# Cross-attention values once per pair, as two 64-row products on separate halves of the array

**Profile.** The page is one execution under the profiler, slowest core; times in us unless marked ns, Lnnn a source line. Parts: engine busy times, 40 slices in busy tenths (PEclk is TensorE's granted clock), DMA queues, the critical chain, the costliest instruction groups (busy, mean ns, idle before and its releaser), DMA issues.

```text
span 1807.7 us, 32021 instructions
## 1 busy us (share of the span) xinstructions
PE 1746.5 (97%) x10933; PEld 1238.5 (69%) x11048; DVE 1410.3 (78%) x4581; ACT 1126.1 (62%) x2570; POOL 271.6 (15%) x429
## 2 busy tenths in 40 slices
PE   9999999888999999999999999999999999989997
PEld 4444445666887787777777787787778778755554
DVE  1243526689889887888888888888888888879996
ACT  1141415476777776677777667767767766557776
POOL 0000000211111111111111111111111112101111
PEclk9999999999999999999999999999999999999999
DMA  7000000111212120121112112111210112000000
GB/s 268 24 1 24 0 1 25 36 36 37 84 59 81 62 96 5 51 73 36 32 42 73 38 36 73 36 43 30 75 41 19 61 54 84 13 1 19 24 24 30
DMA packets 45599, 83.35 MB, mean 46 GB/s; under 512 B 3584, under 2 KB 22528, under 8 KB 45056
## 3 DMA queue, kind: packets, MB, share of 16 engines
q1 hardware_dynamic: 45440, 81.31, 13.7%
HBM read 69.77 MB, written 10.49 MB: 44 GB/s over the span
## 4 chain that ended last, share of the span: by engine, by line
PE 72%; DVE 11%; issue 9%; ACT 5%; POOL 2%; DMA 0%; POOLq 0%; ACTq 0%
PE bank L536 16%; PE bank L592 10%; PE bank L634 8%; PE bank L680 5%; PE bank L612 4%; PE bank L716 3%; PE bank L410 3%; PE bank L496 3%; PE bank L470 3%; PE bank L458 3%; PE bank L488 3%; PE bank L598 3%; PE bank L571 3%; PE bank L437 2%; PE bank L565 1%
## 5 line engine op out<-in xcount | busy, mean ns | idle before, releaser
L978 ACT ACTIVATE pr<-bank,nmx 128x512 f32<-128x512 f32 x256 | 174.6, 690 | 137.1 <-DVE nmx L1354 135.8
L536 PE MATMUL bank<-wqs,XQ 128*128 128x256 f16 x2048 | 245.1, 273 | 4.7 <-DVE x L1239 4.7
L592 PE MATMUL bank<-prT,KV 128*128 128x256 f32 x1024 | 243.4, 381 | 0.0
L634 PE MATMUL bank<-kT,qT 128*128 128x512 f32 x512 | 240.9, 593 | 0.9 <-issue 0.9
L536 PEld LDWEIGHTS bank<-wqs,XQ 128*128 128x128 bf16 x2048 | 197.0, 98 | 43.3 <-DVE x L1239 11.8
L592 PEld LDWEIGHTS bank<-prT,KV 128*128 128x128 f32 x1024 | 190.3, 191 | 50.4 <-issue 22.0
L1524 POOL TENSOR_TENSOR rdev<-gvar,cst 128x7 f32<-128x7 f32 x128 | 191.2, 1493 | 10.0
L1522 POOL TENSOR_TENSOR gvar<-mvB,geps 128x7 f32<-128x7 f32 x128 | 29.2, 228 | 1075.3 <-DVE mvB L1199 1068.3
L966 ACT ACTIVATE yb<-bank,rsT 128x128 bf16<-128x128 f32 x512 | 147.0, 378 | 57.0 <-PE bank L598 57.0
L1354 DVE TENSOR_REDUCE nmx<-bank 128x1 f32<-128x512 f32 x256 | 166.5, 680 | 6.2 <-PE bank L634 3.8
L680 PE MATMUL bank<-identf,pr 128*128 128x128 f32 x1024 | 151.5, 276 | 18.8 <-DVE pr L1219 18.2
(11 more groups left out here) (179 smaller groups left out, 3202.1 us busy)
## 6 DMA issues: line engine op xcount, KB each, us to landing
wa<-in_wgu SPq DMA_DIRECT2D x32, 512.0 KB, 3.7
wst<-in_wcat SPq DMA_DIRECT2D x21, 512.0 KB, 4.1
wpst<-in_wproj SPq DMA_DIRECT2D x8, 1024.0 KB, 6.4
wa<-in_wdn SPq DMA_DIRECT2D x16, 512.0 KB, 3.7
xT<-in_xT SPq DMA_DIRECT2D x4, 1024.0 KB, 6.9
wkx<-in_wkvx SPq DMA_DIRECT2D x8, 512.0 KB, 4.9
tern_gu<-wa SPq DMA_DIRECT2D x16, 256.0 KB, 2.0
wgu<-tern_gu SPq DMA_DIRECT2D x2, 2048.0 KB, 7.3
```

The source lines that it names most:

```text
L536: ins = mm(dst, XQ[:, b, c, k, j * P:(j + 1) * P], w, start=(k == 0 and m == 0), stop=(k == KT - 1 and m == 1))
L592: mm(OB[:, 0:2 * P], KV[:, n % 2, t, P:2 * P], prT[:, st % 2, t, :, :].rearrange("p h s -> p (h s)"), start=(t == 0), stop=(t == ST - 1))
L634: mm(SB_[h][:], qT[:, h, st * P:(st + 1) * P], kT[:, :], start=True, stop=True).then_inc(s["scores_made"], 1)
L978: act_f(pr[:, h, :], SB_[h][:], ACT.Exp, bias=nmx[:, st, h:h + 1], accum_out=su[:, st, h:h + 1]).then_inc(s["exp_done"], 1)
```

**Starting point.**

| | before |
|---|---|
| time, median of 3 | 1812.97 us |
| the profiled execution's own time | 1810.02 us |
| its span | 1807.7 us |
| TensorE (PE) busy | 1746.5 us, 97% |
| VectorE (DVE) busy | 1410.3 us, 78% |
| ScalarE (ACT) busy | 1126.1 us, 62% |
| chain that ended last | PE 72%, DVE 11%, issue 9%, ACT 5% |
| 400 to 1600 us of the span | PE busy 1166.16 us of 1200, DVE 1056.84, ACT 840.06 |

**Task.**

```python
# 8 groups, 2 heads per group, head size 128, 512 rows, 64 context rows
core = _gqa(q, k, v).reshape(b, s, nh * d)       # softmax(q k^T / sqrt(128)) v
kvx = jnp.einsum('bsi,oi->bso', cond, w_kv_x)
kx, vx = jnp.split(kvx, 2, axis=-1)
xout = _gqa(qx, kx, vx).reshape(b, s, nh * d)    # over 64 context rows
cat = jnp.concatenate([core, xout], axis=-1)
catq = _div_clamp_fp8(cat, proj_smooth)
return jnp.einsum('bsi,oi->bso', catq, wproj) * (proj_in_scale * proj_w_scale)
```

**Modification.** The products of the cross-attention values leave `av` and are made once per pair, in tile 1 after `av(T - 1)`: for each head one product of 64 rows and 512 columns, the first from partitions 0 to 63 into bank T0, the second from partitions 64 to 127 into bank T1. `VB` has no zero halves any more. ScalarE writes both to `yb` in one instruction per head (`cross_out`), and `yb` holds four tiles instead of two. The transposes of `pr` in tile 1, which use the same banks, wait for these.

```diff
-        yb = sb(ctx, "yb", [P, 2, D], BF16)
+        yb = sb(ctx, "yb", [P, ST, D], BF16)
-        VB = sb(stB, "VB", [P, 4, 256])
+        VB = sb(stB, "VB", [P, 4, P])
...
             def av(T):
                 for t in range(ST):
-                    mm(OB[:, 0:2 * P], KV[:, n % 2, t, P:2 * P], prT[:, st % 2, t, :, :].rearrange("p h s -> p (h s)"),
+                    ins = mm(OB[:, 0:2 * P], KV[:, n % 2, t, P:2 * P], prT[:, st % 2, t, :, :].rearrange("p h s -> p (h s)"),
                        start=(t == 0), stop=(t == ST - 1))
-                if st == 0:
-                    pe.wait_ge(s["pxt_out"], n + 1)
-                    pe.wait_ge(s["vx_copied"], 32 * (n // 2) + 32)
+                ins.then_inc(s["av_made"], 1)
+
+            def cross_av(n):
+                pe.wait_ge(s["pxt_out"], n + 1)
+                pe.wait_ge(s["vx_copied"], 32 * (n // 2) + 32)
+                pe.wait_ge(s["pt_out"], 2 * (4 * n + 1))
                 for h in range(2):
-                    ins = mm(OB[:, (2 + h) * P:(3 + h) * P], VB[:, n % 4, h * P:(h + 1) * P], pxT[:, st, :], start=True, stop=True)
-                ins.then_inc(s["av_made"], 1)
+                    lo = h * SC
+                    mm(TB_[h][:, :], VB[lo:lo + SC, n % 4, :], pxT[lo:lo + SC, :, :].rearrange("p t s -> p (t s)"),
+                       start=True, stop=True).then_inc(s["cross_made"], 1)
...
                     if T:
                         av(T - 1)
+                    if st == 1:
+                        if T in XTURN:
+                            pe.wait_ge(s["xA_out"], 4 * (KT * (NB - 1) + XTURN[T] + 1))
+                        cross_av(n)
...
                         pe.wait_ge(s["pr_scaled"], 2 * T + h + 1)
-                        if st == 1 and h == 0:
-                            pe.wait_ge(s["pxt_out"], n + 1)
+                        if st == 1:
+                            pe.wait_ge(s["cross_out"], 2 * n + h + 1)
...
             def ob_out(T):
                 act.wait_ge(s["av_made"], T + 1)
-                if T >= 2:
-                    act.wait_ge(s["cq_ready"], T - 1)
-                for c in range(4):
-                    ins = act_f(yb[:, T % 2, c * P:(c + 1) * P], OB[:, c * P:(c + 1) * P], ACT.Copy, scale=rsT[:, T // 16, c:c + 1])
+                if T >= ST:
+                    act.wait_ge(s["cq_ready"], T - ST + 1)
+                for c in range(2):
+                    ins = act_f(yb[:, T % ST, c * P:(c + 1) * P], OB[:, c * P:(c + 1) * P], ACT.Copy, scale=rsT[:, T // 16, c:c + 1])
                 ins.then_inc(s["ob_out"], 1)
+
+            def cross_out(n):
+                if n:
+                    act.wait_ge(s["cq_ready"], 4 * n)
+                for h in range(2):
+                    act.wait_ge(s["cross_made"], 2 * n + h + 1)
+                    act_f(yb[:, :, (2 + h) * P:(3 + h) * P], TB_[h][:, :].rearrange("p (t s) -> p t s", t=ST), ACT.Copy,
+                          scale=rsT[:, n // NB, 2 + h:3 + h]).then_inc(s["cross_out"], 1)
...
                     if T:
                         ob_out(T - 1)
+                    if st == 1:
+                        cross_out(n)
...
             def round_terms(T):
                 dve.wait_ge(s["ob_out"], T + 1)
+                dve.wait_ge(s["cross_out"], 2 * (T // ST) + 2)
```

More of the change, by code:

```diff
@@ L223, in build @@
             bn_ready stats_ready nq_ready pr_scaled xs_sub px_scaled cq_ready acc_done
-            wh_ready wl_ready wp_ready vx_cleared vx_copied
+            wh_ready wl_ready wp_ready vx_copied cross_made cross_out
             abs_loaded abs_made abs_ready winv_ready absum_ready tern_read tern_scaled tern_int tern_made tern_stored
@@ L312, in copy_vx @@
                 sp.wait_ge(s["kvx_out"], u + 1)
-                sp.dma_start(VB[SC:P, even, P:2 * P], VB[0:SC, even, 0:P]).then_inc(s["vx_copied"], 16)
-                sp.dma_start(VB[0:SC, odd, 0:P], VB[SC:P, odd, P:2 * P]).then_inc(s["vx_copied"], 16)
+                sp.dma_start(VB[SC:P, even, :], VB[0:SC, even, :]).then_inc(s["vx_copied"], 16)
+                sp.dma_start(VB[0:SC, odd, :], VB[SC:P, odd, :]).then_inc(s["vx_copied"], 16)
             abs1 = a["wgu"].rearrange("(n r) (c w) -> n (r c) w", n=NABS1, w=WABS)
@@ L833, in kvx_out @@
                     lo = half * SC
-                    ins = copy(VB[lo:lo + SC, (2 * u + half) % 4, half * P:(half + 1) * P], P1[lo:lo + SC, P:2 * P])
+                    ins = copy(VB[lo:lo + SC, (2 * u + half) % 4, :], P1[lo:lo + SC, P:2 * P])
                 ins.then_inc(s["kvx_out"], 1)
@@ L915, in _ @@
                     weighted_out(NB - 1, part)
-            act.wait_ge(s["vx_cleared"], 1)
             kvx_out(0)
@@ L1221, in round_terms @@
             def round_terms(T):
-                par = T % 2
+                par, rows = T % 2, yb[:, T % ST]
                 dve.wait_ge(s["ob_out"], T + 1)
-                own.do(v.tensor_scalar(yb[:, par], yb[:, par], FP8_MAX, -FP8_MAX, ALU.min, ALU.max))
+                dve.wait_ge(s["cross_out"], 2 * (T // ST) + 2)
+                own.do(v.tensor_scalar(rows, rows, FP8_MAX, -FP8_MAX, ALU.min, ALU.max))
                 own.sync()
-                own.do(v.tensor_scalar(ymag.bitcast(U16), yb[:, par].bitcast(U16), 0x7F80, None, ALU.bitwise_and))
+                own.do(v.tensor_scalar(ymag.bitcast(U16), rows.bitcast(U16), 0x7F80, None, ALU.bitwise_and))
                 own.sync()
@@ L1230, in round_terms @@
                 own.sync()
-                own.do(v.tensor_tensor(ysum, yb[:, par], yck[:, par], ALU.add))
+                own.do(v.tensor_tensor(ysum, rows, yck[:, par], ALU.add))
                 own.sync()
@@ L1513, in ln_deviations @@
                 g.tensor_tensor(nbA[:, 0, :], nmA[:], rstdA[:], ALU.mult).then_inc(s["nbA_ready"], 1)
-            g.memset(VB[:], 0.0).then_inc(s["vx_cleared"], 1)
             for b in range(NB - 1):
```

**Predicted.** TensorE was taken to set the pace; 1.3 us of new wait against 1.32 us given back, not all collected, left a 0.2 us loss per pair, some 5 us over 32 pairs: 1818 us, range 1803 to 1831 us.

**Effect.** Run time went up by 0.71%.

The changed kernel takes 1823.76 us (median of 4 runs, 1823.23 to 1829.39), the kernel before 1812.88 us. The ratio is 1.0071, with a 95% interval from 1.0048 to 1.0094: slower by 9 to 17 us (10.9 us by the medians). The profiled execution of the changed kernel took 1829.39 us, 5.6 us more than the others; its granted TensorE clock averaged 0.995 against 0.997 in the others and 0.998 in the profile of before. Part of that lies ahead of the changed stage, whose first transposes of `px` start at 355.6 us instead of 351.4. The 1.00 shown for the clock from 400 to 1600 us is rounded: from 400 to 450 us the mean is 0.97 before and 0.93 after.

What follows compares the result with a forecast made beforehand.

Steps and rivals of the forecast that it cites:

- TensorE's own time: Cross-attention products per pair: 1.76 us becomes 1.71 us, or about 1.28 us, saving 0.48 us, if the array's halves overlap.
- Whether the halves overlap is hidden by the wait for the bank: Tile 1: the transposes of pr start 1.3 us later either way, the new wait hiding the 0.48 us saving.
- The length of the wait: Tile 1: product 0.86 + 0.21 us, then copy 0.61 us; transposes start about 1.75 us after self-attention values, not 0.44.
- What the other tiles give back: The other three tiles return 3 x 0.44 = 1.32 us per pair; the first tile's wait for VectorE absorbs most of its 0.44.
- The prediction's way to a faster time: ScalarE's shorter evacuation lets all 1.32 us be collected, overlap cuts 0.4 us: about 1800 us; chance of faster 0.24.
- The sum: Per pair, 1.3 us later against 1.32 us returned, partly uncollected: net loss 0.2 us, some 5 us over 32 pairs.

**Why the prediction was right about the side and short on the size.**

**The cause.** The changed kernel is slower because the transposes of `pr` in tile 1 must wait for a bank that the new cross product fills and ScalarE empties. That round trip is exposed in every pair; TensorE stands idle for 0.92 us of it. With the cross products put into the banks of the scores instead, the kernel took 1806.13 us; with the same banks as in the change but the products issued before the preceding tile's self-attention values, 1806.98 us. The changed kernel took 1823.76 us and the one before 1812.88 us. Both edits leave the amount of work as it is.

**TensorE's own time.** The prediction had the eight small products of a pair (1.76 us) become 1.71 us, or 1.28 us if the halves of the array overlap. The first figure holds: with both products over all 128 rows ("full depth"; each bank then holds the sum of both heads' values) and in the banks of the scores they took 1.71 us, and that kernel ran level with the one before (ratio 1.0007). The second was too high. An fp32 product is two passes over its columns; the two heads' first passes start 7 ns apart and their second passes 6, while the prediction had the second head wait for the first one's second pass. From the first product to the next work it is 1.06 us where no bank is waited for, and 1.16 with the 0.09 us by which the products start late.

**Whether the halves overlap is hidden by the wait for the bank.** Right. With full-depth products in the changed kernel the products spanned 0.75 us more per pair, and the time was 1822.07 us, no longer than with the halves. The transposes even started 0.19 us sooner, 1.96 us after the self-attention values instead of 2.15.

**The length of the wait: 1.75 us from the self-attention values to the transposes, 1.3 us more than before.** This is the step that was mis-sized: they start 2.15 us after them, 1.70 us later. Two parts make up the 0.40 us. The prediction had the copy start 0.86 + 0.21 = 1.07 us after the self-attention values, the 0.21 being the distance at which a copy followed its product before (889.01 to 889.22); it starts 1.31 us after them. The products start 0.09 us late, and their first passes are recorded at 693 ns against 589 for the second ones, while in full depth both take 592. Second, it took 0.61 us for the copy, from one of the same size into `prT`, with under 0.1 us of handing over; the copy into `yb` takes 0.69 us (median), and from its start to the transposes it is 0.83 us.

**What the other tiles give back: 3 x 0.44 us, of which tile 0 loses part to a wait for VectorE.** About right. In tiles 2 and 3 nearly all is collected (0.86 of 0.88 us). In tile 0 the start of the transposes of `pr` is set by VectorE in both kernels. Before, it scaled `pr` until 913.15 and the transposes started at 913.20. DVE, before, in that tile:

```profile
910.25 1.28 DVE L1354 TENSOR_REDUCE nmx<-bank 128x1 f32<-128x512 f32 x2
...
912.66 0.49 DVE L1219 TENSOR_SCALAR pr<-pr,ri 128x512 f32<-128x512 f32 x1
```

PE and DVE in one tile 0 of the changed kernel:

```profile
919.92 1.88 PE L638 MATMUL bank<-kT,qT 128*128 128x512 f32 x4
921.64 1.89 PE L592 MATMUL bank<-prT,KV 128*128 128x256 f32 x8
923.59 0.81 PE L616 MATMUL bank<-wp,cq 128*128 128x512 bf16 x3
924.47 0.66 PE L688 MATMUL bank<-identf,pr 128*128 128x128 f32 x4
```

```profile
921.52 1.28 DVE L1372 TENSOR_REDUCE nmx<-bank 128x1 f32<-128x512 f32 x2
922.72 1.11 DVE L1226 TENSOR_SCALAR nq<-raw,mvB,rdev 128x128 f32<-128x128 f32 x4
923.74 0.15 DVE L1234 RECIPROCAL ri<-su 128x1 f32<-128x1 f32 x1
923.93 0.49 DVE L1236 TENSOR_SCALAR pr<-pr,ri 128x512 f32<-128x512 f32 x1
```

The scaled `pr` is ready at 924.42 and the transposes start at 924.47. VectorE reaches the maxima 1.60 us after the scores' start (919.92 to 921.52) instead of 2.00 (908.25 to 910.25), which is what is gained in this tile. From the scores to the transposes it is 4.96 us on average over four pairs in a row instead of 5.20, so that 0.24 of the 0.44 us was collected; the pairs differ, with 0.41 us in two of the four and under 0.1 in the other two. The prediction's way to a faster time asked for all of the 1.32 us and for an exposed part 0.4 us shorter; 1.17 us came back, and the exposed part was 0.40 us longer than forecast.

**The sum.** Per pair it is +1.70 in tile 1, -0.86 in tiles 2 and 3, -0.24 in tile 0 and -0.07 between tile 0's transposes and the next scores, together +0.53 us, and that is what four steady pairs in a row show (159.17 against 157.04 us for the four). Over 32 pairs that would be 17 us; from the first pair's transposes of `px` to the last pair's the two traces differ by 15.3 us (1254.2 against 1238.9); the ratio allows 9 to 17 us. The forecast was +0.2 us per pair, some 5 us, and the missing term is the 0.40 us above.

**What remained open.** Taking the wait away, by the score banks, gave back 0.87 us per pair in steady pairs (159.17 against 155.68), close to the 0.92 us of idle time, but 20.7 us in all by the ratios (17.6 by the medians) rather than the 29 us expected (32 x 0.92). Of the first two pairs and the last two the traces show 0.5 us of gain in all; what limits those pairs wasn't tried. The ninth pair even lost 0.5 us: there TensorE waits 3.6 us for VectorE's `nq`, against 2.3 (and 1.0 for `pr`) in the changed kernel, and behind that wait its clock is at half (1.2 instead of 2.4 GHz) for 3.4 us, which gives the mean of 0.76 over 7 us below, while in the changed kernel it is full. Score banks first, then the changed kernel, each with its wait and the stretch around it:

```profile
PE bank L577 <- DVE nq L1226: 3.6, 1, 3.6
709.00:716.00 7.00, 4.79 (x22) 3.65 (x23) 6.06 (x26) 3.14 (x7) 2.35 (x3) 0.76 0.00 1
```

```profile
PE bank L577 <- DVE nq L1226: 2.3, 1, 2.3
714.00:721.00 7.00, 4.68 (x26) 2.86 (x25) 5.54 (x24) 3.94 (x9) 2.87 (x3) 1.00 0.00 1
```

The granted clock also averaged less over all runs with the score banks (0.994, from 0.990 to 0.996) than over those of the changed kernel (0.9965, from 0.995 to 0.997). Within the ten runs of the score banks, 0.001 of clock goes with 1.5 us, so that an estimate from these puts about 4 us of the shortfall down to the clock.

**What to carry to other kernels.**

When small products are merged into a few large ones, ask first which bank they write and who needs it next. A merged result has to be complete before its evacuation can start, and if TensorE's next work in program order uses the same bank, product, copy and handover all lie on the path; here that cost 1.70 us per pair where the other tiles gave back 1.17. Put such a product into a bank that is next used later than the copy ends (here the scores' banks, next used 3.3 us after the products' start), or issue it ahead of work that doesn't need the bank, and only then count what TensorE itself saves.

**What the runs showed of the hardware.**

- Two products of 64 rows each on separate halves of the array, with two fp32 passes of 512 columns, ran side by side: 1.13 us from the first start to the last end against 1.88 us for two full-depth ones, which use all 128 rows. The Trainium skill, "TensorE: Matmul & The Clock Gate", Part 3, says that packed products in different row groups start about 4 ns apart; here it is 6 to 7 ns.
- Going to half-array products and back isn't free. Behind full-depth work they start 0.09 us late, their first passes take 0.10 us longer than the second ones, and the next full-depth work starts 1.06 us after them where two streamed passes alone are 0.86 us (half of the 1.71 us of two full products). In full depth the weight load for a pass starts within 2 ns of the start of the pass ahead of it; here it starts 0.31 us after the last 256-column pass ahead of the halves (one every 0.22 us), and 0.52 us after the last pass of the halves (a full one takes 0.43 us), so some 0.09 us after each stream. The Trainium skill, "TensorEngine Tiling (Array Packing)", Key Properties, says that a change of tiling mode drains TensorE, and the trace agrees.
- Side by side also means complete together: the copy of the first bank started 1.31 us after the self-attention values with the halves and 1.12 us after them with products in sequence. Where the first result is what is waited for, the overlap brings nothing: 1823.76 us with the halves and 1822.07 in full depth.
- In the ninth pair TensorE's clock fell to half (1.2 GHz) for 3.4 us behind a wait of 3.6 us in the kernel with the score banks, and behind one of 2.8 us in the changed kernel in full depth, but stayed full (1.00) behind one of 3.2 us at the same place in the kernel before.
